# Two expert layers of a fused graph network: order of transposes, products, GpSimd's work and weight rounding

## The diff under test

In layer 0, TensorE's order within a group becomes first products, transposes, second products, next layer's product; ScalarE's follows it. ScalarE makes the normalised rows that VectorE made, straight into `yb`, by a bias that VectorE sets once. VectorE adds beta to the old rows ahead of the wait for the first root, and four passes behind that root become two. GpSimd subtracts the node rows' rounded part (`h_lo_part`) behind the first root, for a group earlier by one. In the last layer the transposes also go behind the first products; GpSimd gathers ahead of scattering, with a wait for VectorE's slot rows; ScalarE rounds the next expert's weights in groups 1 and 2 of an expert instead of 2 and 3; VectorE subtracts them ahead of the transposed rows.

```diff
@@ ScalarE, layer 0
+            def ln1_again(g, s):
+                if not (isinstance(g, int) and g < 2):
+                    act.wait_ge(s_yr, YR + g - 1)
+                for t in range(GT):
+                    n = bass.ds(g * GT + t, 1)
+                    i_ = act.activation(yb[:, s, t, :], x[:, n, :].rearrange("p a d -> p (a d)"), ACT.Identity, bias=ln1_bias[:, n], scale=rstd1[:, n])
+                i_.then_inc(s_z, 1)
+
             def ffn0(g, s=None):
                 fixed = isinstance(g, int)
                 s = g % 2 if s is None else s
+                if not (fixed and g == G - 1):
+                    hidden0(g + 1, 1 - s)
                 if not (fixed and g < 2):
                     T2_copy(g - 2, s)
                 if not (fixed and g == G - 1):
-                    hidden0(g + 1, 1 - s)
+                    ln1_again(g + 1, 1 - s)
                 if not (fixed and g >= G - 3):
                     x_hi(g + 3, 1 - s)
                 if not (fixed and g < 2):
                     h_copy(g - 2, s)
@@ ScalarE, last layer
                     q, s = e * QE + j, j % 2
+                    if not (last and j == QE - 1):
+                        hidden5(q + 1, 1 - s, of_expert(e, es, j + 1)[1])
                     if not (last and j >= QE - 2):
                         T5_hi(q + 2, s)
-                    if not (last and j == QE - 1):
-                        hidden5(q + 1, 1 - s, of_expert(e, es, j + 1)[1])
-                    if j >= 2 and not last:
+                    if 1 <= j <= 2 and not last:
                         act.wait_ge(s_wE[1 - es], uses(e + 1, 1 - es, 64))
-                        for k in range(2 * j - 4, 2 * j - 2):
+                        for k in range(2 * j - 2, 2 * j):
                             split_weights(e + 1, 1 - es, k)
@@ GpSimd, layer 0
                     root(s_vB, s_rB, g, rstd[:, 1 - s, :], var[:, 1 - s, :])
+                if not (fixed and g < 3):
+                    h_lo_part(g - 3)
                 if not (fixed and g == G - 1):
                     hidden0_lo(g + 1, 1 - s, range(4))
                 if not (fixed and g == 0):
                     root(s_v2, s_r2, g, rstd2[:, 1 - s, :], var2[:, 1 - s, :])
-                if not (fixed and g < 2):
-                    h_lo_part(g - 2)
@@ GpSimd, last layer
                         hidden_lo(q + 1, 1 - s)
-                    if not (fixed and q == 0):
-                        scatter_results(q - 1, es if j else 1 - es, j - 1 if j else QE - 1)
                     if not (fixed and e == E - 1):
                         if j == 0:
                             pool.wait_ge(s_from, e + 2)
-                            pool.nop(nofuse=True)
+                        pool.wait_ge(s_xn, q + 3)
+                        pool.nop(nofuse=True)
                         gather_rows(1 - es, j)
+                    if not (fixed and q == 0):
+                        scatter_results(q - 1, es if j else 1 - es, j - 1 if j else QE - 1)
@@ VectorE, layer 0
-                for t in range(GT):
-                    v.tensor_scalar(z[:, t, :], x[:, bass.ds(g * GT + t, 1), :].rearrange("p a d -> p (a d)"),
-                                    mv1[:, bass.ds(g * GT + t, 1), 0:1].rearrange("p a d -> p (a d)"),
-                                    rstd1[:, bass.ds(g * GT + t, 1)], ALU.subtract, ALU.mult).then_inc(s_dve, st.up())
-                settle()
-                v.tensor_tensor(z, z, wide(b2B), ALU.add).then_inc(s_dve, st.up())
+                dve.wait_ge(s_z, Z1 + g + 1)
+                v.tensor_tensor(y, y, wide(b2B), ALU.add).then_inc(s_dve, st.up())
                 settle()
                 dve.wait_ge(s_oB, g + 1)
-                v.tensor_tensor(y, ps[0:P, 4 + s, :].rearrange("p (t d) -> p t d", t=GT), z, ALU.add).then_inc(s_oBe, 1)
+                v.tensor_tensor(y, ps[0:P, 4 + s, :].rearrange("p (t d) -> p t d", t=GT), y, ALU.add).then_inc(s_oBe, 1)
                 dve.wait_ge(s_oBe, g + 1)
                 ln_stats(lambda t: y[:, t, :], s, stat, mv, var, s_vB)
                 if not (fixed and g >= G - 3):
                     x_lo(g + 3, 1 - s)
+                v.tensor_tensor(xs, xs, wide(beta), ALU.add).then_inc(s_dve, st.up())
                 dve.wait_ge(s_rB, g + 1)
                 for t in range(GT):
-                    v.tensor_scalar(z[:, t, :], y[:, t, :], mv[:, s, t, 0:1], rstd[:, s, t:t + 1], ALU.subtract, ALU.mult).then_inc(s_dve, st.up())
-                settle()
-                v.tensor_tensor(z, z, wide(gamma), ALU.mult).then_inc(s_dve, st.up())
-                settle()
-                v.tensor_tensor(z, z, wide(beta), ALU.add).then_inc(s_dve, st.up())
-                settle()
-                v.tensor_tensor(xs, xs, z, ALU.add).then_inc(s_dve, st.up())
+                    i_ = v.scalar_tensor_tensor(z[:, t, :], y[:, t, :], mv[:, s, t, 0:1], gamma[:, :], ALU.subtract, ALU.mult)
+                i_.then_inc(s_yr, 1)
+                dve.wait_ge(s_yr, YR + g + 1)
+                settle()
+                for t in range(GT):
+                    row = x[:, bass.ds(g * GT + t, 1), :].rearrange("p a d -> p (a d)")
+                    v.scalar_tensor_tensor(row, z[:, t, :], rstd[:, s, t:t + 1], row, ALU.mult, ALU.add).then_inc(s_dve, st.up())
@@ VectorE, last layer
+                    if j >= 2 and not last:
+                        for k in range(2 * j - 4, 2 * j - 2):
+                            split_weights(e + 1, 1 - es, k)
                     if not (last and j >= QE - 2):
                         T5_lo(q + 2, s)
                     if not (last and j >= QE - 3):
                         _, es3, j3 = of_expert(e, es, j + 3)
                         dve.wait_ge(s_xe[1 - s], uses(q + 3, 1 - s, 16 * GT))
                         slot_rows(q + 3, 1 - s, es3, j3)
-                    if j >= 2 and not last:
-                        for k in range(2 * j - 4, 2 * j - 2):
-                            split_weights(e + 1, 1 - es, k)
@@ TensorE, layer 0
-                if not (fixed and g < 2):
-                    T2(g - 2, s)
                 if not (fixed and g == G - 1):
                     hidden0(g + 1, 1 - s)
                 if not (fixed and g < 2):
-                    H(g - 2, s)
+                    T2(g - 2, s)
...
                 i_.then_inc(s_oB, 1)
+                if not (fixed and g < 2):
+                    H(g - 2, s)
@@ TensorE, last layer
                     q, s = e * QE + j, j % 2
-                    if not (last and j >= QE - 2):
-                        T5(q + 2, s)
                     if not (last and j == QE - 1):
                         if j == QE - 1:
                             pe.wait_ge(s_wlo, e * 4 + 6)
                         hidden5(q + 1, 1 - s, of_expert(e, es, j + 1)[1])
+                    if not (last and j >= QE - 2):
+                        T5(q + 2, s)
```

More of the change, by code:

```diff
@@ L213, in build @@
         b2B = b2A
+        ln1_bias = cnt
         gamma = sb("gamma", [P, D])
@@ L444, in build @@
         s_tabs, TABS = s_t1, G
+        s_lnb, LNB = s_v0, 1
+        s_z, Z1 = s_csel, G
+        s_yr, YR = s_hist, 3 * len(CB)
         QN = E * ST // GT
@@ L783, in _ @@
             act.activation(rt[:, 11, 0:2], rt[:, 10, 0:2], ACT.Exp, accum_out=rt[:, 9, 4:5]).then_inc(s_e1x, 1)
-            act.wait_ge(s_wbc, 1)
-            act.wait_ge(s_wB, 96)
             def x_hi(g, s):
@@ L833, in ffn0 @@
                     h_copy(g - 2, s)
+            act.wait_ge(s_lnb, LNB + 1)
+            ln1_again(0, 0)
+            act.wait_ge(s_wbc, 1)
+            act.wait_ge(s_wB, 96)
             for k in range(2):
@@ L1065, in ffn0 @@
                     root(s_v2, s_r2, g, rstd2[:, 1 - s, :], var2[:, 1 - s, :])
-                if not (fixed and g < 2):
-                    h_lo_part(g - 2)
             hidden0_lo(0, 0, range(4))
-            in_turns(pool, steps, ffn0, G, 2, 3, 2)
+            in_turns(pool, steps, ffn0, G, 4, 3, 2)
             root(s_vB, s_rB, G, rstd[:, (G - 1) % 2, :], var[:, (G - 1) % 2, :])
+            h_lo_part(G - 3)
             root(s_v2, s_r2, G, rstd2[:, (G - 1) % 2, :], var2[:, (G - 1) % 2, :])
@@ L1483, in _ @@
             ln1_rows(G - 1, (G - 1) % 2)
+            settle()
+            v.scalar_tensor_tensor(ln1_bias[:, :], mv1[:, :, 0:1].rearrange("p t a -> p (t a)"), -1.0, rstd1[:, :], ALU.mult, ALU.mult).then_inc(s_lnb, 1)
             dve.wait_ge(s_t1e, G)
```

## What the kernel has to compute

```python
# layer 0 of experts: one router result for all nodes, top 2 experts of 8, hidden 512 each
xf = layernorm(x)
h = gelu(einsum('nd,edf->enf', xf, W1) + b1)          # exact gelu
y = einsum('enf,efd->end', h, W2) + b2
out = einsum('ne,end->nd', w_dense, y)                # only two experts have a weight
x = x + (layernorm(out + xf) * gamma + beta)
# second graph layer: h = layernorm(x) @ W, then sums of h over edges
# last layer of experts: each node to one expert, capacity 977, hidden 1024
buf = zeros((8, 977, 256)).at[idx, pos].set(layernorm(x), mode='drop')
hmid = relu(einsum('ecd,edf->ecf', buf, w1) + b1)
ybuf = einsum('ecf,efd->ecd', hmid, w2) + b2
x = x + nan_to_num(ybuf[idx, pos] * prob)
```

## Baseline

| | us |
|---|---|
| median of 3 runs | 3140.08 (3138.17 to 3143.79) |
| profiled execution, its own time | 3142.72 |
| its span in the profile | 3140.8 |
| PE busy | 2263.5 (72%) |
| DVE busy | 2007.7 (64%) |
| POOL busy | 2063.9 (66%) |
| ACT busy | 912.4 (29%) |

### One profiled run, no edit

The page is one execution under the profiler, slowest core; times in us unless marked ns, Lnnn a source line. Parts: engine busy times, 40 slices in busy tenths (PEclk is TensorE's granted clock), DMA queues, the critical chain, the costliest instruction groups (busy, mean ns, idle before and its releaser), DMA issues.

```text
span 3140.8 us, 49316 instructions
## 1 busy us (share of the span) xinstructions
PE 2263.5 (72%) x14349; PEld 2075.1 (66%) x14350; DVE 2007.7 (64%) x2935; ACT 912.4 (29%) x2492; POOL 2063.9 (66%) x1707
## 2 busy tenths in 40 slices
PE   0000047679999977898789984888887777699997
PEld 0000036658888867776788883767676667689887
DVE  8889976632323222366688886965654467488887
ACT  0000002210111110133555542444544411355543
POOL 5777877777777776010455553778777731588886
PEclk9999998875555555699899996998988885799999
DMA  6543344554444444121111114777777743323231
GB/s 205 151 116 93 84 124 140 154 161 125 116 116 113 113 103 118 45 73 53 38 50 51 52 49 127 190 199 189 193 193 189 196 127 104 81 63 86 62 91 31
DMA packets 341379, 358.30 MB, mean 114 GB/s; under 512 B 209280, under 2 KB 248560, under 8 KB 340997
## 3 DMA queue, kind: packets, MB, share of 16 engines
q1 hardware_dynamic: 209410, 196.62, 21.7%
q0 software_dynamic: 105984, 93.52, 13.1%
q10 hardware_dynamic: 25853, 66.46, 6.8%
HBM read 234.79 MB, written 122.74 MB: 114 GB/s over the span
## 4 chain that ended last, share of the span: by engine, by line
POOL 30%; PE 28%; issue 17%; DVE 13%; DMA 6%; SPq 4%; ACT 1%; POOLq 0%; DVEq 0%; ACTq 0%
POOL sorted L1012 18%; PE ps L2007 13%; POOL mid L1087 5%; POOL h_lo L1051 4%; PE ps L2056 3%; PE ps L2156 2%; DMA h_in_r<-h_parts 2%; DVE yb L1897 2%; PE ps L2034 2%; PE ps L2175 2%; DVE hT L1623 2%; SPq L605 1%; DVE yb L1895 1%; SPq L604 1%; POOL rstd L1021 1%
## 5 line engine op out<-in xcount | busy, mean ns | idle before, releaser
L2007 PE MATMUL ps<-big 128*128 128x65 f32 x2380 | 528.6, 419 | 86.1 <-issue 50.5
L2007 PEld LDWEIGHTS ps<-big 128*128 128x128 f32 x2380 | 514.0, 331 | 101.9 <-issue 101.3
L1087 POOL DMA_INDIRECT mid<-h_rows,idx_a x400 | 484.3, 1211 | 135.3 <-issue 117.3
L1021 POOL TENSOR_TENSOR rstd<-var,neg_half 125x2 f32<-125x2 f32 (+1 forms) x75 | 63.1, 842 | 379.1 <-DVE var L1442 379.0
L1387 DVE TENSOR_TENSOR big<-ps,big 128x1792 f32<-128x1792 f32 x85 | 171.6, 2020 | 205.0 <-PE ps L2007 162.2
L1012 POOL DMA_INDIRECT sorted<-yb,idx_a x200 | 239.2, 1196 | 83.9 <-issue 60.0
L1012 POOL DMA_INDIRECT sorted<-mid,idx_b x200 | 237.5, 1188 | 60.9 <-issue 60.6
L1012 POOL DMA_INDIRECT sorted<-xh,idx_b x200 | 237.4, 1187 | 60.9 <-issue 60.6
L1012 POOL DMA_INDIRECT sorted<-wk,idx_a x200 | 237.2, 1186 | 61.0 <-issue 60.3
L2156 PE MATMUL ps<-mid 125*128 125x96 f32 x1600 | 222.9, 302 | 59.0 <-issue 28.7
L2156 PEld LDWEIGHTS ps<-mid 125*128 125x128 f32 x1600 | 215.0, 216 | 70.2 <-issue 51.0
(11 more groups left out here) (335 smaller groups left out, 6440.3 us busy)
## 6 DMA issues: line engine op xcount, KB each, us to landing
h_in_r<-h_parts SPq DMA_DIRECT2D x245, 256.0 KB, 4.3
big<-sorted ACTq DMA_DIRECT2D x85, 469.0 KB, 4.0
sorted<-hT SPq DMA_DIRECT2D x73, 469.0 KB, 7.3
mid<-in_L_ffn_w SPq DMA_DIRECT2D x16, 1024.0 KB
hid_x<-hT ACTq DMA_DIRECT2D x25, 500.0 KB
mid<-hid_x SPq DMA_DIRECT2D x25, 500.0 KB, 3.4
h_parts<-h_part_r SPq DMA_DIRECT2D x25, 500.0 KB
mid<-h_rows,idx_a POOLq DMA_INDIRECT x400
```

Source lines behind the costliest of these rows:

```text
L1087: nc.gpsimd.indirect_dma_start(mg4[:, s, i, :], None, h_rows, bass.IndirectOffsetOnAxis(idx4[:, s, i:i + 1], 0)).then_inc(s_gk[s], 16)
L2007: i_ = mm(banks[:, bass.ds(o_, CW)], node_hot[:, s % 2, i, :], rows2[:, s, i, 0:CW], start=False, stop=True, skip_group_check=True)
```

## Forecast, written ahead of the run

VectorE's serial body was taken to bound layer 0's groups, and VectorE's collision with GpSimd's subtractions to stay in the last layer. 3140 less 36 (layer 0) and 12 (last layer) gave 3092 us, range 3066 to 3116.

## Timing with the edit

Change in run time: -1.8%.

The changed kernel took 3085.35 us (3084.26 to 3086.72), against 3140.14 us: a ratio of 0.9824, 95% interval 0.9807 to 0.9841. It is 54.8 us faster.

The account below looks back on a forecast made before the run.

Parts of the forecast that it names:

- VectorE's serial body set the group of layer 0: Layer 0: VectorE's serial body sets the 15.4 us group; TensorE, 13.6 us busy, becomes the limit once it is shortened.
- two long passes would leave the body and the beta addition would hide in the wait for the root: Layer 0, VectorE: two passes of 1.6 us leave, beta's addition moves into the root's wait; 3 us or more.
- The gain forecast for layer 0: Layer 0: groups of 13.9 us, 1.5 us less each, times 24, give 36 us.
- the transposes behind the first products help layer 0 by their slack: Layer 0, TensorE: transposes behind the first products give some 5 us more slack for VectorE's rows.
- The gain forecast for the last layer: Last layer: 0.4 us less a group, times 31, gives 12 us.
- gathers ahead of scatters help there by sparing GpSimd the wait for VectorE: Last layer, GpSimd: gathering before scattering spares its wait for VectorE; part of the 0.4 us a group.
- TensorE would gain by not waiting for the slot rows at its head: Last layer, TensorE: no more wait for slot rows at its head; part of the 0.4 us a group.
- the collision of VectorE with GpSimd's four subtractions: Last layer: VectorE's 5.72 us addition, started just ahead of GpSimd's 4.94 us of subtractions, still collides after the change.
- The feared slower case: Last layer: moved weight splits hold TensorE at each expert; with layer 0's new loop, 3155 us; slower overall 0.04.
- The feared new loop through ScalarE's late copies in layer 0: Layer 0: the new order makes ScalarE's late copies a loop eating its gain; with held splits, 3155 us; slower overall 0.04.

## Afterwards

### Why the prediction was right in its cause, and where its terms were off

The forecast was 3092 us, range 3066 to 3116, and faster; measured were 3085.35 us. The main cause is the shorter VectorE body in layer 0: put in alone, with every order as before, it took the kernel from 3139.37 to 3095.69 us, 43.7 of the 54.8 us.

**That VectorE's serial body set the group of layer 0, and TensorE would once it was short: right.** Before, TensorE was busy 44.23 us of 50 in one window and waited 17.6 us in 200 for VectorE's rows. With VectorE's body alone changed it was busy 50.00 of 50. With the orders of TensorE, ScalarE and GpSimd alone changed it still waited 18.0 us in 200, at a granted clock of 1.00, and the kernel took 3149.27 us.

**That two long passes would leave the body and the beta addition would hide in the wait for the root, 3 us or more together: right.** With the body alone changed, a group is 2.0 us shorter and VectorE waits 1.9 us for the second root (29.0 in 15 groups), of which 0.8 is the root itself, and 0.4 us for products (6.6 in 15). Its turn is then about 3.5 us shorter, an estimate from these numbers. At the end of the layer, where GpSimd no longer subtracts hidden values, one body can be read from end to end on VectorE. Before:

```profile
1877.09 1.67 DVE L1588 TENSOR_SCALAR xh<-x,mv,rstd 125x256 f32<-125x256 f32 x2 [0.81 <-POOL rstd L1021]
...
1888.21 0.74 DVE L1588 TENSOR_SCALAR xh<-x,mv,rstd 125x256 f32<-125x256 f32 x2 [0.81 <-POOL rstd L1021]
```

After:

```profile
1841.07 0.74 DVE L1605 TENSOR_SCALAR xh<-x,mv,rstd 125x256 f32<-125x256 f32 x2 [0.81 <-POOL rstd L1037]
...
1849.94 0.74 DVE L1605 TENSOR_SCALAR xh<-x,mv,rstd 125x256 f32<-125x256 f32 x2 [0.81 <-POOL rstd L1037]
```

The body went from 11.1 to 8.9 us there, but 0.9 us of that is a collision: the first pass of before took 1.67 us instead of 0.74 beside GpSimd's subtraction of node rows. So the work itself is some 1.3 us shorter. In the steady part the body took 15.4 us before, where most passes behind the first root ran beside GpSimd's subtractions at 1.6 to 1.7 us each instead of 0.7. The multiplication by gamma and the addition of beta, the two passes that left the run behind the root, took 1.46 and 1.42 us on average, about twice the 0.69 us that each takes alone.

**The gain forecast for layer 0, 36 us by a group of 13.9 us, was too small.** The forecast read 13.6 us of work a group out of TensorE's busy time in one window, and added 0.3 us. That busy time was no floor: before, TensorE was busy 181.6 us of 1600 to 1800 for 1411 matmuls, 13.9 us for a group's 108; without waits, in the changed kernel, 108 take 13.4 us. 24 groups less by 2.0 us are 48 us, and the last second product did come 48.9 us sooner. Only 41.3 of them reached the end of the layer.

**That the transposes behind the first products help layer 0 by their slack, some 5 us: wrong.** The slack was not needed once the body was short, and the price of the new orders was missing from the sum. The next layer's product stands behind the second products, GpSimd's work on the node rows follows it, and the last groups' node rows start their stores later. In both kernels three such stores stand one after the other in the chain that ended last, each behind the one before. The first of them, start and duration in us, before (first fence) and after (second):

```profile
1878.92 8.18 DMA h_parts<-h_part_r
```

```profile
1837.90 8.19 DMA h_parts<-h_part_r
```

It started 10.2 us ahead of the last second product before, and 2.3 us ahead of it after; the other two took 9.68 and 11.59 us before, 9.68 and 11.73 after. From the last second product to the last node product it was 16.7 us before, 17.3 with the body alone, 24.3 with the full change and 24.1 with the orders alone. So the full change ends layer 0 5.5 us later than the body alone (last node product at 1864.5 against 1859.0), and the orders alone made the kernel 9.9 us slower. Which of the three reordered engines makes the delay was not separated.

**The gain forecast for the last layer, 12 us by 0.4 us a group, lay between what two ways of measuring give.** The two traces have 17.2 us less for it; on its own, with layer 0 as before, the whole of it gave 7.5 us. Of two kernels that left the last layer alone, that layer took 419.5 and 420.9 us in the traces, where the profiled run of before had 425.0, so a few of the 17 us are the scatter of single runs. Against those two, the 407.8 us of the full change are 11.7 and 13.1 us less, and the 410.9 us of the kernel with the last layer's changes alone 8.6 and 10.0 less. The rest stays open: the difference of the full change to VectorE's body alone (10.3 us, and 5.5 us more for the later end of layer 0) lies above the 7.5 us, but the interval of the body's ratio, 0.9836 to 0.9895, is 18 us wide.

**That gathers ahead of scatters help there by sparing GpSimd the wait for VectorE: right.** Alone they gave 8.4 us, and GpSimd's 5.5 us of waits for VectorE in 200 us went away. **That TensorE would gain by not waiting for the slot rows at its head: not shown.** With that order alone the kernel took 3136.65 us, within the uncertainty of 3139.37; TensorE waited 19.0 us in 200 one step later, for the low parts of weights and rows.

**That the collision of VectorE with GpSimd's four subtractions stays: right, but it moved.** Before, VectorE's last addition to the results took 5.72 us beside a run of GpSimd's of 4.94 us. In the kernel after, VectorE (first fence) and GpSimd (second) in one group, start and duration in us:

```profile
2851.79 0.70 DVE L1914 TENSOR_TENSOR yb<-yb,big 125x512 f32<-125x512 f32 x1
2852.62 7.49 DVE L1856 TENSOR_TENSOR w_lo<-mid,w_hi 128x1024 fp32r<-128x1024 f32 x2
2860.03 0.66 DVE L1861 TENSOR_TENSOR xT_lo<-ps,xT_hi 128x500 fp32r<-128x500 f32 x1
```

```profile
2852.93 4.95 POOL L1147 TENSOR_TENSOR h_lo<-x,h_hi 128x500 fp32r<-128x500 f32 x4
2858.07 2.02 POOL L1160 DMA_INDIRECT big<-x_rows,idx_a  x1 [0.19 <-issue]
```

The addition takes 0.70 us, and two weight subtractions take 7.49. Another pass of VectorE has come beside GpSimd's run, and VectorE is busy 43 to 47 us of 50 in the last layer after. That fits how little moving work about gave there, but no run took the collision away, so it is not shown as the cause.

The Trainium skill, page "SBUF — State Buffer", section "Who interferes with whom", says that a VectorE instruction with two SBUF inputs contends with a GpSimd instruction that reads SBUF, over a port pair that one of them holds for the whole instruction. The trace agrees for the addition of beta, 1.64 us beside the subtractions and 0.68 us in its new place. A subtraction of VectorE with one input in PSUM was not lengthened. In the kernel with the gathers alone moved (VectorE first, then GpSimd) it took its 0.68 us inside GpSimd's run, at 2856.97, right behind an addition with two SBUF inputs that took 1.60:

```profile
2855.25 1.60 DVE L1898 TENSOR_TENSOR yb<-yb,big 125x512 f32<-125x512 f32 x1
2856.97 0.68 DVE L1845 TENSOR_TENSOR xT_lo<-ps,xT_hi 128x500 fp32r<-128x500 f32 x1
```

```profile
2854.73 5.83 POOL L1130 TENSOR_TENSOR h_lo<-x,h_hi 128x500 fp32r<-128x500 f32 x4 [1.95 <-ACT h_hi L936]
```

The feared slower case, weight splits that hold TensorE at each expert, did not come: with the last layer's changes alone the kernel took 3128.93 us with the splits moved and 3133.22 without, and TensorE's waits ahead of the first products were 11.7 and 12.9 us in 200. The feared new loop through ScalarE's late copies in layer 0 did not come either: TensorE was busy 50.00 of 50.

### What to carry to other kernels

When one engine waits at the head of each turn for another whose body runs serially, more slack for the wait gives nothing; the body of the late engine has to get shorter, by passes merged or moved to an idle engine. Once it is short, put work that feeds stores as early as it was: an order that costs nothing in the steady part can be paid for at the end of the layer, here by some 7 us. Taking one pass out of a collision with another engine's run gives little when the next pass takes its place there; beta's addition kept its 0.68 us because its new place is ahead of that run, during the root.

### What was unexpected in the hardware

In the kernel before, an addition of VectorE's with both inputs in SBUF is recorded from 2859.67 us, 0.22 us ahead of GpSimd's first subtraction, and yet ended at 2865.39, behind all four (from 2859.89, 4.94 us): a recorded start ahead of the run did not spare it. But a place behind the whole run is not the rule: with the gathers alone moved, the same addition started 0.52 us behind GpSimd's first subtraction and was done in 1.60 us, with most of the run still to come. What decides between the two is not shown. Even a copy of 8 indices a partition was held: 3.13 us on average with the whole new last layer, against 0.17 us before.

GpSimd's work is lengthened too. In the kernel after, its root of two numbers a partition took 1.20 us at 1673.37, beside VectorE's subtraction of two SBUF inputs at 1673.34 (0.68 us), and 0.69 us at 1668.93, where VectorE only waited.
